# Cross-attention with text and image tokens: the low half of Q made by VectorE straight from PSUM

## The edit

ScalarE copies Q only once, into qhi, and signals q_high. VectorE waits for that, subtracts qhi from the bank into qlo and releases the bank (kq_free). It does so ahead of g_blocks at u = 4 and at the end of u = 7. GpSimd's low_q is gone, and the transfers of Q wait for kq_free instead of q_low.

```diff
 # ScalarE, kq
-                    copy(qhi[par][:, 0:2, :], q)
-                    copy(qlo[par][:, 0:2, :].bitcast(f32), q).then_inc(kq_free, 1)
+                    copy(qhi[par][:, 0:2, :], q).then_inc(q_high, 1)
                 elif piece == Q2:
-                    copy(qhi[par][0:ROWS[2], 2, :], sharedP[0:ROWS[2], 0:S])
-                    copy(qlo[par][0:ROWS[2], 2, :].bitcast(f32), sharedP[0:ROWS[2], 0:S]).then_inc(kq_free, 1)
+                    copy(qhi[par][0:ROWS[2], 2, :], sharedP[0:ROWS[2], 0:S]).then_inc(q_high, 1)
 # VectorE
+            def low_q(b, par, piece):
+                if not is_batch(b):
+                    return
+                dve.wait_ge(q_high, 2 * b + 1 + (piece == Q2))
+                if piece == Q01:
+                    v.tensor_tensor(qlo[par][:, 0:2, :], sharedP[:, 0:2 * S].rearrange("p (m s) -> p m s", m=2),
+                                    qhi[par][:, 0:2, :].bitcast(f32), ALU.subtract).then_inc(kq_free, 1)
+                else:
+                    v.tensor_tensor(qlo[par][0:ROWS[2], 2, :], sharedP[0:ROWS[2], 0:S],
+                                    qhi[par][0:ROWS[2], 2, :].bitcast(f32), ALU.subtract).then_inc(kq_free, 1)
...
                     if u == 4:
+                        low_q(b + 2, par, Q01)
                         g_blocks(b + 1, 1 - par)
+                    if u == 7:
+                        low_q(b + 2, par, Q2)
 # GpSimd
-            def low_q(b, par, piece):
...
-                    if u == 6:
-                        low_q(b + 2, par, Q01)
...
-                    if u == 8:
-                        low_q(b + 2, par, Q2)
 # transfers
-                    sp.wait_ge(q_low, 2 * (b + 3))
+                    sp.wait_ge(kq_free, KQ * (b + 3))
                     copy_parts(qs[par], qhi[par], qlo[par], (0, 0, 1), qs_in[par])
```

More of the change, by code:

```diff
@@ L193, in cross_attention @@
         k_low, kd_ready, vbd_ready = sem("k_low"), sem("kd_ready"), sem("vbd_ready")
-        q_low, g_spread = sem("q_low"), sem("g_spread")
+        q_high, g_spread = sem("q_high"), sem("g_spread")
         split_hi, x_split, oT_done = sem("split_hi"), sem("x_split"), sem("oT_done")
```

## What the kernel has to compute

```python
q   = heads(x @ W_q);  k_t, v_t = heads(text @ W_k), heads(text @ W_v)
p   = softmax(q @ k_t.T * Dh**-0.5)
txt = p @ v_t
sem = l2norm(p @ text) @ l2norm(ip).T                 # per head
pip = softmax(q @ k_ip.T * Dh**-0.5 + 0.5 * sem) * mask[:, None]
out = (txt + pip @ v_ip) @ W_out + b_out + x
```

## Where the time went without the edit

| | before |
|---|---|
| median of 3 runs | 966.32 us |
| profiled execution: its time / its span | 966.16 / 964.4 us |
| TensorE matmul busy | 919.0 us (95%) |
| VectorE busy | 799.1 us (83%) |
| ScalarE busy | 732.5 us (76%) |
| GpSimd busy | 609.5 us (63%) |
| both ScalarE copies into qlo | 32 x 592 ns and 32 x 410 ns (medians) |
| GpSimd subtraction into qlo | 64.4 us in 64 operations |

### Its profile

One profiled execution on the slowest core, in us unless ns is written; L12 is line 12 of the kernel. 1 busy time (PEld: TensorE's weight loads), 2 busy tenths in 40 slices (PEclk: granted clock), 3 DMA queues, 4 the chain that ended last, 5 costly groups with the idle time before them and its releaser, 6 DMA issues.

```text
span 964.4 us, 25215 instructions
## 1 busy us (share of the span) xinstructions
PE 919.0 (95%) x7210; PEld 894.3 (93%) x7210; DVE 799.1 (83%) x3972; ACT 732.5 (76%) x2569; POOL 609.5 (63%) x552
## 2 busy tenths in 40 slices
PE   5679999999999999999999999999999999999994
PEld 4579999999999999999999999999999999999883
DVE  3749888888888888888888888888888888888882
ACT  2368888788788887888888788788877878888760
POOL 2537676666776766667676666767666667676441
PEclk9779999999999999999999999999999999999995
DMA  7255444545444444544455445345454544543300
GB/s 221 64 128 141 121 124 124 126 124 138 115 115 122 129 126 121 137 115 121 120 122 129 126 128 143 97 122 129 121 129 121 140 111 115 128 122 102 95 29 28
DMA packets 112286, 114.97 MB, mean 119 GB/s; under 512 B 16194, under 2 KB 105236, under 8 KB 112148
## 3 DMA queue, kind: packets, MB, share of 16 engines
q1 hardware_dynamic: 111620, 113.18, 46.3%
q10 hardware_dynamic: 528, 0.17, 0.1%
HBM read 41.53 MB, written 10.81 MB: 54 GB/s over the span
## 4 chain that ended last, share of the span: by engine, by line
PE 90%; DVE 4%; SPq 2%; ACT 1%; DMA 1%; POOL 1%; issue 1%; ACTq 0%; DVEq 0%; POOLq 0%
PE yP L480 30%; PE sharedP L353 22%; PE transP L467 14%; PE scoresP L456 7%; PE sharedP L425 5%; PE sharedP L397 2%; PE sharedP L395 2%; PE sharedP L431 2%; PE sharedP L399 2%; SPq L280 2%; DMA y_both<-in_wvi 1%; PE sharedP L380 1%; DVE yp L759 1%; PE sharedP L417 1%; ACT prob L623 1%
## 5 line engine op out<-in xcount | busy, mean ns | idle before, releaser
L480 PE MATMUL yP<-rhs,probT 116*128 116x138 f32 x2560 | 354.8, 281 | 0.0
L623 ACT ACTIVATE prob<-scoresP,negmax 128x116 f32<-128x116 f32 x1280 | 354.3, 371 | 0.0
L759 DVE SCALAR_TENSOR_TENSOR yp<-yP,prob 128x116 f32<-128x116 f32 x1280 | 278.4, 273 | 80.0 <-PE yP L480 79.8
L480 PEld LDWEIGHTS yP<-rhs,probT 116*128 116x128 f32 x2560 | 323.1, 190 | 0.0
L989 POOL TENSOR_TENSOR rnorm<-norm2c,expo 128x24 f32<-128x24 f32 x64 | 225.3, 3521 | 54.9 <-DVE norm2c L802 54.9
L746 DVE TENSOR_REDUCE negmax<-scoresP 128x4 f32<-128x464 f32 x320 | 202.6, 633 | 19.2 <-PE scoresP L456 12.8
L609 ACT COPY probT<-transP 116x512 f32<-116x512 f32 x320 | 190.8, 596 | 31.2 <-PE transP L467 31.2
L467 PE MATMUL transP<-ident,prob 128*116 128x128 f32 x1280 | 193.6, 274 | 0.7 <-ACT probT L609 0.4
L467 PEld LDWEIGHTS transP<-ident,prob 128*116 128x116 f32 x1280 | 141.2, 135 | 4.0 <-issue 1.8
L456 PE MATMUL scoresP<-ks,qs 128*128 128x240 f32 x640 | 136.8, 296 | 7.3 <-ACT prob L623 4.0
L938 POOL TENSOR_TENSOR clo<-cT,cvhi 128x480 fp32r<-128x480 f32 x32 | 39.7, 1240 | 136.4 <-ACT cvhi L602 136.4
(11 more groups left out here) (126 smaller groups left out, 1781.5 us busy)
## 6 DMA issues: line engine op xcount, KB each, us to landing
qs<-qhi SPq DMA_DIRECT2D x128, 96.0 KB, 2.2
ks<-kdhi SPq DMA_DIRECT2D x128, 90.0 KB, 2.2
xn_both<-in_x SPq DMA_DIRECT2D x32, 320.0 KB, 4.8
out_y<-y_both SPq DMA_DIRECT2D x32, 320.0 KB, 5.0
xT<-in_xt SPq DMA_DIRECT2D x32, 256.0 KB, 3.0
qs<-qhi SPq DMA_DIRECT2D x128, 64.0 KB, 2.1
cT<-in_ctxt SPq DMA_DIRECT2D x32, 240.0 KB, 3.0
ks<-kdhi SPq DMA_DIRECT2D x128, 60.0 KB, 2.0
```

What stands on the lines that cost most here:

```text
L480: last = mm(yP[u % 2][:, h // 2, r * YW:(r + 1) * YW], probT[:, u % 2, h, :], rhs[par][:, u // QB * 2 + h // 2, r * ZW:r * ZW + YW], start ...
L623: last = nc.scalar.activation(prob[:, (2 * par + u) % 4, h, :], sc[:, h, 0:T], ACT.Exp, bias=negmax[:, u % 2, h:h + 1])
L759: last = v.scalar_tensor_tensor(yp[:, h, :], yP[u % 2][:, h // 2, at:at + T], 1.0, prob[:, (2 * par + u) % 4, h, :], ALU.mult, ALU.mult, a ...
```

## Timing with the edit

New time over old: 1.0322, so slower.

| | before | after |
|---|---|---|
| median of the comparison | 965.8 us (964.59 to 967.01, 4 runs) | 996.92 us (995.61 to 998.23, 4 runs) |
| span of the profiled execution | 964.4 us | 994.7 us |
| TensorE matmul busy | 919.0 us (95%) | 926.6 us (93%) |
| VectorE busy | 799.1 us (83%) | 785.0 us (79%) |
| ScalarE busy | 732.5 us (76%) | 709.5 us (71%) |

The ratio is 1.0322, with a 95% interval of 1.0302 to 1.0342: slower by 31 us, about half of the 64 us that were forecast. One number in the table is odd. VectorE took over 35 us of subtractions (32 x 0.69 and 32 x 0.42 us), yet it is busy for 14 us less.

The account below looks back on a forecast made before the run. TensorE was taken to bound the kernel; 30 batches x 2.2 us = 66 us on top of 966 gives 1032, with a little off for the lighter ScalarE: 1030 us, range 1004 to 1046.

Parts of the forecast that it names:

- TensorE was the bound: Steady stretch: TensorE busy 299.83 of 300 us, so work taken from ScalarE and GpSimd shortens nothing by itself.
- stands still ahead of g_blocks: VectorE before g_blocks: waits about 1.4 us for the qhi copy, then subtracts for 692 ns; g_blocks starts 2.2 us late.
- one step earlier, at the transposition of K: Before the last piece of Q: part of TensorE's 2.2 us idle time was to show already at K's transposition.
- the step from g_blocks starting 2.2 us late to TensorE standing idle for 2.2 us: From g_blocks through row maximum, exponentials and transposed K copies: no room, so 2.2 us late becomes 2.2 us TensorE idle.
- The forecast of 2.2 x 30 = 66 us: Whole kernel: 2.2 us lost in each of thirty batches that run with both the units and a later batch's Q.
- The second subtraction, forecast at nothing: The smaller subtraction delays VectorE about another 0.7 us, but VectorE soon waits for TensorE anyway; counted as nothing.

## Review

### Why the forecast direction was right and its size wrong

g_blocks, in what follows, is a copy of 1044 columns and two multiplications of 40 columns that VectorE does once a batch.

Right: TensorE was the bound. It was busy 299.83 of 300 us in the steady stretch, and work taken off ScalarE shortened nothing. With only the last third of Q changed, which takes 0.4 us off ScalarE and puts 0.42 us on VectorE per batch, the kernel took 964.28 us against 965.26 us.

Right: VectorE, working in order, stands still ahead of g_blocks until ScalarE has copied Q (1.46 us, forecast 1.4) and then subtracts (0.69 us, forecast 0.69). This is the main cause of the slowdown. The delay runs through the next row maxima and exponentials to the copies of the transposed K, and TensorE waits for the last of these before the last third of Q: 18.2 us in 29 waits from 100 to 920 us, where the kernel before has one such wait, of 1.1 us. The kernel before with the wait alone put in took 1003.77 us against 965.26 us. With the subtraction behind g_blocks instead, at the same work, the changed kernel took 988.86 us. So place decides and not the amount of work.

Not as forecast: a part of the delay was to show one step earlier, at the transposition of K. That came only 0.05 us later after the scores of its unit (5.02 instead of 4.97 us); the loss lies behind it.

Wrong: the step from g_blocks starting 2.2 us late to TensorE standing idle for 2.2 us. It took g_blocks to be as long in its new place as in its old one. In the old place it ran beside GpSimd's two context operations (into clo and cvlo). Its copy took 1.09 us and one of its two small multiplications stood behind GpSimd until that one's operation ended at 512.85 us; it needed 2.20 us in all. In the new place GpSimd had finished these and had no Q to subtract any more, and g_blocks took 0.97 us. That gave back 1.2 of the 2.15 us of wait and subtraction, so the maximum came 0.92 us late and TensorE lost 0.89 us a batch. The forecast of 2.2 x 30 = 66 us became 0.89 x 29 = 26 us. Two runs show that GpSimd is the reason. With one GpSimd multiplication added at that place to the changed kernel, on tiles that g_blocks does not touch, the copy went from 0.75 to 1.40 us and the kernel from 996.92 to 1015.04 us. In the kernel before with the wait alone, where GpSimd still subtracts Q, g_blocks came as late and took 2.04 us.

The Trainium skill has this on its page "SBUF — State Buffer", section "SBUF: two separate sides": VectorE and GpSimd share one pair of ports, as "an exclusive lock, not a bandwidth split", taken for a whole instruction by whichever starts first, a GpSimd operation or a VectorE operation in a two-port mode or with two SBUF inputs (the last only against a GpSimd operation that reads SBUF). The traces agree with that rule: a multiplication of 40 columns that takes 0.19 us (median) alone took up to 1.33 us in the kernel before, and with the GpSimd multiplication added the copy ended 0.63 us after that multiplication did.

The rows that would have told it lay in the trace of before (shortest, median and longest duration in ns, first and last start in us):

```profile
L776 DVE TENSOR_TENSOR rhs<-ip_products,ipinv x64: 176/192/1329, 45.7 to 901.8; 116x40 f32<-116x40 f32 x64
...
L772 DVE COPY rhs<-rhs x32: 753/1095/1101, 44.8 to 901.0; 116x1044 f32<-116x1044 f32 x32
```

Both multiplications have the same shape, their mean is 622 ns but their median 192 ns, and the copy has 753 ns at the least and 1095 ns as a median. Here the longer durations were a wait for GpSimd, and the rows name no releaser for it.

Missed: the start. In the two batches ahead of the first unit the subtraction stands behind VectorE's one-off work and the clearing of the stacks, and TensorE waited 7.1 and 5.7 us for the bank. With only these two subtractions put earlier the kernel took 990.97 us instead of 996.92 us: 4 to 6 of the 31 us, as its profiled execution was only 4 us shorter. The forecast counted 30 batches with units and none of those before them.

The second subtraction, forecast at nothing, costs nothing that could be measured: with it alone the kernel took the 964.28 us above, and in the whole change TensorE has no wait for it from 100 to 920 us.

### What to carry to other kernels

An operation put into an engine's order ahead of others costs its wait as well as its work, and the wait can be the larger part; find out what stands behind it and whether TensorE hangs on that. When a change shifts VectorE operations in time or takes GpSimd operations away, price the VectorE operations anew: with the least duration in the trace where GpSimd will be idle beside them, with the long one where it will still be at work. Moving work off one engine also moves the release of the buffers, and a start phase whose order was right for the old owner can be wrong for the new one.

### What the runs showed that was not expected

GpSimd does not disturb all of VectorE's work. Over all batches of the changed kernel with one GpSimd multiplication added beside g_blocks (shortest, median and longest duration in ns, first and last start in us):

```profile
L771 DVE COPY rhs<-rhs x32: 752/1397/1746, 50.0 to 949.0; 116x1044 f32<-116x1044 f32 x32
...
L844 DVE TENSOR_TENSOR qlo<-sharedP,qhi x32: 690/691/692, 28.2 to 921.1; 128x512 fp32r<-128x512 f32 x32
```

The subtraction out of PSUM, with one input in SBUF, keeps its 0.69 us although GpSimd's added operation starts in the middle of it (in one batch at 509.28, in 509.11 to 509.80), while the copy from SBUF to SBUF goes to 1.4 us and more. The copy alone moves 1044 columns in 0.75 us, where the subtraction needs 0.69 us for 512. The Trainium skill, "VectorE: DVE Perf Modes", section "Mode 2×_2P — use both read ports for one tensor", says that a float32 copy within SBUF can stream half of its tensor through each of two ports; the two durations agree with that. By these two pages of the Trainium skill, it is the operation that also uses the shared port that is fast alone and slow in company.

GpSimd pays too: its multiplication into cvlo takes 1.49 us beside g_blocks in the kernel before and 1.21 us in the kernel after, where g_blocks comes later.
